# Queue orders of an attention and mixture-of-experts kernel: x sums on VectorE, maxima by transposition, the output projection in two places of a turn

## The diff under test

It reorders the queues of all four compute engines in the turns and in the drain, has VectorE instead of GpSimd form the sums of x for samples 2 to 4, splits the attention's output projection and its addition into two places of a turn, joins two small products of the variance into one, and spreads the weights' maxima by a transposition in place of a matmul. In the diff, `...` marks what is left out.

```diff
         sth = sb("sth", [P, 6])
-        mvh = sb("mvh", [P, 2])
+        mvh = sb("mvh", [P, 3])
+        dh2 = mvh[:, 2:3]
         muh = sb("muh", [P, 1])
-        dh2 = sb("dh2", [P, 1])
         veh = sb("veh", [P, 1])
...
         ps_mu = bank[7][:, 0:1]
-        ps_var = bank[7][:, 1:2]
+        ps_var = bank[7][:, 1:3]
         ps_router = bank[7][:, 16:16 + CT * 2 * E]
...
-            def w_low_sums(n, between=lambda: None):
+            def w_low_sums(n):
                 e, w = n // 3, n % 3
...
                 for n in range(4):
-                    if n == 2:
-                        between()
                     last = nc.gpsimd.tensor_tensor(wfl[e % 2][w][:, WS1 + n], sums_view(e % 2, w)[:, n],
...
             def turn(i, has):
-                if has(4):
+                if has(4) and i < 6:
                     x_sums(i - 4)
...
-                if i >= 2:
-                    (w_sums, w_low_blocks, w_low_sums)[(i - 2) % 3]((i - 2) // 3, deviation)
+                if i in (2, 5):
+                    w_sums((i - 2) // 3, deviation)
+                if i in (3, 6):
+                    w_low_blocks((i - 3) // 3, deviation)
+                if i in (4, 7):
+                    w_low_sums((i - 4) // 3)
+                    deviation()
...
                 inverse_deviation_h(6)
-                x_sums(4)
                 x_low(4)
...
                 nc.scalar.copy(tg[TX], ps_g[q % 2][:]).then_inc(g1_ready, 1)
+                if q > 0:
+                    first_products_up(q)
+
+            def first_products_up(q):
                 act.wait_ge(u_mm["p1"], q + 1)
...
                 since(act, var_mm, i - 1)
-                nc.scalar.activation(dh2[:], ps_mu, ACT.Square, bias=mvh[:, 0:1], scale=-1.0)
+                nc.scalar.activation(dh2, ps_mu, ACT.Square, bias=mvh[:, 0:1], scale=-1.0)
                 since(act, z1_done, i - 1)
...
                                              accum_out=rsum[:, j:j + 1]).then_inc(exp_done, 1)
+                        if j == 1 and i in (3, 6):
+                            w_high_blocks((i - 3) // 3)
+                if has(1):
+                    tx_of(i)
                 if has(2):
...
                     nc.scalar.activation(wrh, wr_raw[:], ACT.Copy, scale=scale[:, NW:NW + 1]).then_inc(wrh_ready, 1)
-                if i == 3:
-                    w_high_sums(0)
-                if i == 6:
-                    w_high_sums(1)
-                if has(1):
-                    tx_of(i)
                 if has(0):
...
                     x_copied(i - 3)
+                if i in (3, 6):
+                    w_high_sums((i - 3) // 3)
+                if has(3):
                     x_high(i - 3)
-                if i == 2:
-                    w_high_blocks(0)
-                if i == 5:
-                    w_high_blocks(1)
...
                 tx_of(8)
+                first_products_up(0)
                 x_copied(5)
...
                 route_inhibition(0)
+                route_weights(0)
                 hid_of(9)
-                route_weights(0)
                 gate11(0)
+                high11(0)
                 normalised_2(9)
-                high11(0)
                 x_high_sums(5)
+                gate22(0)
                 x_copied(6)
+                high22(0)
                 x_high(6)
+                gate21(0)
+                gate12(0)
                 normalised_2(10)
-                gate22(0)
+                high21(0)
+                first_products(1)
+                high12(0)
                 x_high_sums(6)
-                high22(0)
                 x_copied(7)
-                gate21(0)
                 x_high(7)
-                high21(0)
-                gate12(0)
-                first_products(1)
                 x_high_sums(7)
-                high12(0)
                 w_high_down(2)
...
                 dve.wait_ge(var_mm, i - 1)
-                nc.vector.tensor_scalar(veh[:], ps_var, LN_EPS, None, ALU.add).then_inc(veh_ready, 1)
+                nc.vector.tensor_scalar(veh[:], ps_var[:, 0:1], ps_var[:, 1:2], LN_EPS, ALU.add, ALU.add).then_inc(veh_ready, 1)
...
                 dve.wait_ge(sth_done, i)
-                nc.vector.bn_aggr(mvh[:], sth[:]).then_inc(mvh_ready, 1)
-
-            def attention_added(i):
+                nc.vector.bn_aggr(mvh[:, 0:2], sth[:]).then_inc(mvh_ready, 1)
+
+            def attention_added(i, tiles=range(CT)):
                 dve.wait_ge(res_added, (i - 1) * CT)
-                for j in range(CT):
+                for j in tiles:
                     a = acc[:, (i - 2) * CT + j]
...
                     copy_probT(i, 3, has)
+                if has(4) and i >= 6:
+                    x_sums(i - 4)
                 if has(2):
...
                     router_weights_maximum()
-                if i in (1, 4, 7):
-                    weights_maximum((i - 1) // 3)
                 if i == 2:
...
                     statistics_h(i)
+                if has(5):
+                    read_logits(i - 5)
+                if i in (1, 4, 7):
+                    weights_maximum((i - 1) // 3)
                 if i in (2, 5):
...
                     w_in_place((i - 2) // 3)
-                if has(5):
-                    read_logits(i - 5)
+                if has(2):
+                    attention_added(i, (0,))
                 if has(-1) and i != 0:
...
                 if has(2):
-                    attention_added(i)
+                    attention_added(i, (1,))
                     statistics_2(i)
...
                 copy_probT(8, 1, has_of(8))
+                x_sums(4)
                 copy_probT(8, 3, has_of(8))
...
                 variance_h(9)
+                route_distances(0)
+                z_second(9)
                 statistics_2(8)
-                z_second(9)
-                route_distances(0)
-                shift_2(9)
                 sum_w(0)
                 hidden11(0)
+                shift_2(9)
                 attention_added(9)
                 x_sums(5)
+                sum_22(0)
                 statistics_2(9)
-                weights_scale(2)
+                sum_21(0)
+                hidden22(0)
                 shift_2(10)
-                w_in_place(2)
-                read_logits(4)
-                sum_22(0)
-                sum_21(0)
-                x_sums(6)
-                hidden22(0)
                 sum_12(0)
...
                 hidden12(0)
+                read_logits(4)
+                x_sums(6)
+                weights_scale(2)
                 sum_u2(1)
+                w_in_place(2)
                 x_sums(7)
...
                 sum_w(q)
-                if q == 2:
-                    route_zone(1)
                 if q == 3:
...
                 if q == 2:
+                    route_zone(1)
                     route_top(M1)
...
                 product(q, 0, "p1", ps_g[q % 2], True, g_mm)
+                if q > 0:
+                    products1_up(q)
+
+            def products1_up(q):
                 if q % 4 == 0:
-                    pe.wait_ge(wl_ready, e * 3 + 2)
+                    pe.wait_ge(wl_ready, q // 4 * 3 + 2)
                 since(pe, u21_ready, q)
...
                 pe.wait_ge(mu_ready, i - 1)
-                nc.tensor.matmul(ps_var, mean_w[:], mvh[:, 1:2], start=True, stop=False)
-                nc.tensor.matmul(ps_var, mean_w[:], dh2[:], start=False, stop=True).then_inc(var_mm, 1)
+                nc.tensor.matmul(ps_var, mean_w[:], mvh[:, 1:3], start=True, stop=True).then_inc(var_mm, 1)
...
-            def attention_out(i, has):
+            def attention_out(i, has, tiles=range(CT)):
                 pe.wait_ge(hid_ready, i - 1)
-                for j in range(CT):
+                for j in tiles:
                     if has(0) and j == 0:
...
                 since(pe, w_scaling, 5 * n - 4)
-                nc.tensor.matmul(ps_max(n), am[:, n:n + 1].broadcast_to([P, P]), ident[:], start=True, stop=True) \
-                    .then_inc(am_spread, 1)
+                nc.tensor.transpose(ps_max(n), am[:, n:n + 1].broadcast_to([P, P]), ident[:]).then_inc(am_spread, 1)
...
                 pe.wait_ge(wr_am, 1)
-                nc.tensor.matmul(ps_max_router, am[:, NW:NW + 1].broadcast_to([P, P]), ident[:], start=True, stop=True) \
-                    .then_inc(wr_spread, 1)
+                nc.tensor.transpose(ps_max_router, am[:, NW:NW + 1].broadcast_to([P, P]), ident[:]).then_inc(wr_spread, 1)
...
                     values(i)
+                if has(2):
+                    attention_out(i, has, (0,))
                 if has(3):
...
                     spread_router_maximum()
+                if has(2):
+                    attention_out(i, has, (1,))
                 if i in (1, 4, 7):
                     spread_maximum((i - 1) // 3)
-                if has(2):
-                    attention_out(i, has)
...
                 attend(8, has_of(8))
+                products1_up(0)
                 router(8)
...
```

(8 more changed lines are left out.)

## What the kernel has to compute

```python
x = x + tanh(g_xattn) * xattn(layernorm(x), ctx)      # x, ctx: (8, 256, 512)
x = x + tanh(g_ffn) * ffn(layernorm(x))

def xattn(in1, in2):                 # per sample
    theta = (theta_w @ in2).T + theta_b              # 512 x 128
    phi = phi_w @ in1 + phi_b                        # 128 x 512
    p = softmax(theta @ phi)                         # 512 x 512
    t = (p @ ((g_w @ in1).T + g_b)).T                # 128 x 512
    h = relu((t - mean(t)) * rsqrt(var(t) + eps) * gamma + beta)   # over all of t
    return out_w @ h + out_b + in2

def ffn(x):                          # 8 experts, 512 x 512 weights
    w = golden_weights(sigmoid(x @ Wr / temperature))
    return sum(w[..., e] * ((silu(x @ Wg[e]) * (x @ Wu[e])) @ Wd[e]) for e in range(8))
```

## Where the time went without the edit

| what | value |
|---|---|
| median of 3 runs | 1099.96 us (1099.84 to 1100.76) |
| profiled execution, its own time | 1100.4 us |
| its span in the trace | 1098.5 us |
| TensorE matmul busy | 1074.1 us (98%) |
| VectorE, ScalarE, GpSimd busy | 642.0, 428.7, 493.0 us |
| mean granted clock of TensorE | 0.997 |

### Profiler output for the unedited kernel

One profiled execution on the slowest core, in us unless ns is written; L12 is line 12 of the kernel. 1 busy time (PEld: TensorE's weight loads), 2 busy tenths in 40 slices (PEclk: granted clock), 3 DMA queues, 4 the chain that ended last, 5 costly groups with the idle time before them and its releaser, 6 DMA issues.

```text
span 1098.5 us, 13724 instructions
## 1 busy us (share of the span) xinstructions
PE 1074.1 (98%) x5078; PEld 516.2 (47%) x5078; DVE 642.0 (58%) x1108; ACT 428.7 (39%) x637; POOL 493.0 (45%) x460
## 2 busy tenths in 40 slices
PE   9998988899999999999999999999999999999999
PEld 6555554344444444444444444444444444444444
DVE  4878767787645554556455545555555555554444
ACT  4687764444314432433233423333233314432221
POOL 3379884556316631554135522563166316631111
PEclk9999999999999999999999999999999999999999
DMA  6121100111101110001001110111011101100112
GB/s 211 40 90 64 41 18 1 39 39 39 39 1 39 39 39 1 11 29 42 36 1 39 39 39 1 39 39 39 1 39 39 39 1 39 39 1 1 39 38 77
DMA packets 22209, 39.68 MB, mean 36 GB/s; under 512 B 2688, under 2 KB 3584, under 8 KB 22144
## 3 DMA queue, kind: packets, MB, share of 16 engines
q1 hardware_dynamic: 21008, 38.29, 10.5%
q10 hardware_dynamic: 1136, 0.53, 0.2%
HBM read 34.62 MB, written 4.19 MB: 35 GB/s over the span
## 4 chain that ended last, share of the span: by engine, by line
PE 85%; DVE 6%; POOL 3%; issue 2%; ACT 2%; DMA 1%; SPq 0%; DVEq 0%; POOLq 0%; ACTq 0%
PE bank L1376 16%; PE bank L1379 16%; PE bank L1378 16%; PE bank L1449 10%; PE bank L1448 10%; PE bank L1447 10%; PE bank L1525 1%; PE bank L1572 1%; PE bank L1536 1%; POOL xl L461 1%; PE bank L1485 1%; PE bank L1489 1%; PE bank L1514 1%; DMA tiles<-in_ctx_dram 1%; POOL wset L500 1%
## 5 line engine op out<-in xcount | busy, mean ns | idle before, releaser
L1376 PE MATMUL bank<-xh,wset 128*128 128x512 f16 x896 | 340.2, 380 | 7.3 <-DVE tiles L1001 1.9
L1378 PE MATMUL bank<-xl,wset 128*128 128x512 f16 x896 | 340.1, 380 | 0.0
L1379 PE MATMUL bank<-xh,wset 128*128 128x512 f16 x896 | 339.9, 379 | 0.0
L517 POOL TENSOR_TENSOR slot_l<-tiles,slot_h 128x512 f16<-128x512 f32 x128 | 148.2, 1158 | 420.3 <-ACT slot_h L681 420.1
L681 ACT CAST slot_h<-tiles 128x512 f16<-128x512 f32 x128 | 79.1, 618 | 395.6 <-PE bank L1449 164.1
L1447 PE MATMUL bank<-wset,slot_h 128*128 128x512 f16 (+1 forms) x516 | 194.7, 377 | 0.6 <-POOL slot_l L517 0.6
L1448 PE MATMUL bank<-wset,slot_h 128*128 128x512 f16 (+1 forms) x516 | 194.7, 377 | 0.0
L1449 PE MATMUL bank<-wset,slot_l 128*128 128x512 f16 (+1 forms) x516 | 194.7, 377 | 0.0
L1295 DVE SCALAR_TENSOR_TENSOR acc<-bank,coef,acc 128x512 f32<-128x512 f32 x127 | 94.8, 750 | 152.0 <-PE bank L1449 151.1
L1001 DVE TENSOR_TENSOR tiles<-bank,tiles 128x512 f32<-128x512 f32 x160 | 110.3, 689 | 80.6 <-PE bank L1379 43.5
L1004 DVE SCALAR_TENSOR_TENSOR tiles<-bank,h_scale,tiles 128x512 f32<-128x512 f32 x160 | 119.6, 747 | 57.9 <-PE bank L1379 57.3
(11 more groups left out here) (169 smaller groups left out, 1133.9 us busy)
## 6 DMA issues: line engine op xcount, KB each, us to landing
raw<-in_L_ffn_Wg_dram SPq DMA_DIRECT2D x8, 1024.0 KB, 5.2
raw<-in_L_ffn_Wu_dram SPq DMA_DIRECT2D x8, 1024.0 KB, 5.1
raw<-in_L_ffn_Wd_dram SPq DMA_DIRECT2D x8, 1024.0 KB, 5.2
tiles<-in_ctx_dram SPq DMA_DIRECT2D x8, 512.0 KB, 3.6
out_dram<-acc SPq DMA_DIRECT2D x15, 256.0 KB, 2.0
acc<-in_x_dram SPq DMA_DIRECT2D x7, 512.0 KB, 5.9
acc<-in_x_dram ACTq DMA_DIRECT2D x1, 512.0 KB, 4.3
wset<-in_L_xattn_ln_gamma_dram SPq DMA_DIRECT2D x1, 256.0 KB, 3.9
```

The source lines that it names most:

```text
L517: nc.gpsimd.tensor_tensor(slot_l[:, o], of, slot_h[:, o], ALU.subtract).then_inc(hl_ready, 1)
L1376: nc.tensor.matmul(ps[:], a, xh[:, form_x, k, tok], start=(fresh and k == 0), stop=False, skip_group_check=True)
L1378: nc.tensor.matmul(ps[:], a, xl[:, form_x, k, tok], start=False, stop=False, skip_group_check=True)
L1379: last = nc.tensor.matmul(ps[:], b, xh[:, form_x, k, tok], start=False, stop=(k == 1), skip_group_check=True)
```

## Forecast, written ahead of the run

TensorE was taken to bound the kernel almost everywhere, with about 10 us idle ahead of about 250 us; 3.5 us from the turns and 3.5 us from the drain made 7 us: 1093.0 us, 8 times in 10 between 1086.0 and 1099.0.

## Timing with the edit

The kernel needs nearly the same time, 0.35% less.

| | before | after |
|---|---|---|
| median | 1100.3 us (1099.18 to 1102.66) | 1096.44 us (1094.82 to 1097.58) |
| ratio | | 0.9965 (0.9955 to 0.9975) |
| profiled execution, its span | 1100.4, 1098.5 us | 1095.99, 1094.1 us |
| mean granted clock of TensorE | 0.997 | 0.995 |

The change makes the kernel 3.9 us faster (2.8 to 5.0). The line of busy times and instructions on the profile's page says in which form: before, then after.

A forecast was written before the change was run, and what follows sets the result against it.

The forecast's parts named there:

- Nothing large is removed: Whole change: one product fewer per variance, maxima as transpositions, four subtractions moved to VectorE; the gain must come from order.
- The turns were to gain 3.5 us: Attention turns: earlier logits and half an output projection ahead of the mean, with some clock, give 5 us, 3.5 kept.
- Both waits (3.7 and 1.3 us): Turns: the mean's product on TensorE waits 3.7 us for the router's logits to be read, 1.3 us for the statistics.
- will end the next wait: Turns: VectorE, busy 34.16 of 40.11 us, and GpSimd, 36.15, limit the gain, so 3.5 of 5 us is kept.
- the strongest way to the other side: Earlier attention addition delays the next turn's projections 0.7 us in seven turns, drain only swaps waits: about 1104 us.
- Some clock was to be won back: Turns: four output projections after long waits lost 1.7 us to the lower clock level; some of it returns.
- The drain was to gain 3.5 us: Drain: two groups of products go ahead of the transposition waiting 4.4 us for the normalised rows; 3.5 us kept.
- the 26 us of the drain: Drain, last attention steps interleaved with the first expert's products: TensorE busy 21.03 of 26.45 us, 5.4 us idle.

## Looking back

### Why the prediction was right in direction, near in the drain by other waits, and wrong in the turns and in the small products

The kernel became 3.9 us faster (ratio 0.9965, 0.9955 to 0.9975), and the main cause of the net gain is two small edits to TensorE's own work: joining the two products of the variance, and spreading the maxima by a transposition. Those two edits alone made the kernel before 2.2 us faster (1.2 to 3.1); the whole change without them was 0.8 us faster, with no difference inside its interval. The new queue orders nearly cancel: the drain's alone gave 3.1 us, the turns' alone cost 1.9 us. The three parts add up to 3.4 us, which agrees with 3.9 us within their intervals of about 1 us each way. The forecast, 1093.0 us and 7 us of gain, lay the right way and 3.4 us too far.

- **"Nothing large is removed", and so nothing was put into the sum for it.** This step failed. A spread took TensorE 0.325 instead of 0.437 us, 25 times, and a variance 0.57 instead of 0.79 us, 8 times: 4.6 us of work. From 300 to 1000 us TensorE has no gaps to hide such work, and 2.0 to 2.1 us of it came off the experts' time in both pairs of traces, with the old orders and with the new: that is the 19 spreads from 275 us on, at 0.112 us each. Of the other 2.5 us, ahead of the experts where TensorE waits, 0.1 us shows in the measured gain with the old orders (2.2 us) and 1.0 us with the new ones (3.1 us), which the intervals of about 1 us don't tell apart. The Trainium skill's page "Perfetto Trace Analysis", section "Transposes", asks for the transpose operation in place of a standard matmul, since special logic skips the arithmetic; the trace agrees, with one instruction of 0.27 us for two.
- **The turns were to gain 3.5 us, as VectorE reads the logits earlier and half an output projection covers the statistics.** This step failed in its sum. Both waits (3.7 and 1.3 us) did vanish, but the new turn orders alone made the kernel 1.9 us slower (0.9 to 2.9), with 7.5 us of other waits in the turns: for the normalised rows, for theta, for the first weight's maximum. In their trace the turn of sample 5 is 2.6 us shorter, those of samples 1 and 7 are 1.3 and 3.0 us longer. The forecast had said that VectorE and GpSimd "will end the next wait" and priced that at 1.5 us; it cost the whole gain and more. It had also read one wait wrongly: 1.8 of the 3.7 us lay in the turn of sample 6, where VectorE scaled no weight but sat idle for 2.15 us until ScalarE's copy brought the input of the statistics, and read the logits right behind them.
- **The wait for the normalised rows had been named as the strongest way to the other side.** It came true in the traces: the addition of the attention's first half ahead of the next normalisation makes the projections wait 1.4, 0.9 and 0.5 us in three turns. The kernel as a whole was still not slower.
- **Some clock was to be won back.** That failed. Before, four output projections of the turn of sample 5 ran at the lower level, 1.2 GHz (3.48 us for 1.82 us); after, four scores of the last turn did (3.48 us for 1.88 us). In both cases a wait of about 2 us stood right ahead, but such a wait does not always bring the lower level: with the new turn orders alone the same four scores took 1.95 us behind a wait of 1.96 us. The mean granted clock of the profiled executions went from 0.997 to 0.995, where 0.001 is about 1.1 us of the span (an estimate, for an engine that is busy all the time).
- **The drain was to gain 3.5 us, with two groups of products ahead of the transposition that waited 4.4 us.** The size held, the path did not, and so the nearness is partly luck. The drain's orders alone gave 3.1 us (2.1 to 4.1), and that wait fell to 0.8 us, but two new ones took its place: a router now waits 4.6 us for logits which VectorE reads only after scaling a weight matrix and forming four x sums, and a transposition of the probabilities waits 2.5 us. What TensorE got back are three waits of the first expert's products that the forecast did not name, 5.0 us together: 1.7 us for GpSimd's low parts of the weight's sums, 1.7 and 1.6 us for what ScalarE makes of earlier products. Two of the three lay outside the 26 us of the drain whose idle time the forecast had counted. This is read from the traces; no run put a single move of the drain back.

What is not settled: which of the moves in the turns costs the 1.9 us, and how much of the 2.5 us of small work ahead of the experts comes off. The spans of the two traces put the small edits alone at 3.5 us; the profiled execution of before was 0.7 us above and that with the small edits 0.5 us below the median of its runs, which makes up the 1.3 us to the measured 2.2 us.

Moving one more copy on ScalarE in the changed kernel took away the 2.2 us wait for theta and shortened the last turn from 22.2 to 20.1 us, and the time stayed (1096.57 against 1096.44 us): the turn before rose by 1.3 us, and the drain's granted clock fell from 0.95 to 0.92. A wait in such a net of queues has no price of its own.

### What to carry to other kernels

Where one engine is busy all the time in most of the span, count the change's effect on that engine's instructions first, small ones too, times how often they run. Here what came off in the stretch without gaps came off the time in full (2.1 us), and of the 2.5 us that came off among waits at most 1 us can be seen. Waits that several engines hand round are priced only by trying the order as a whole: half a dozen waits of 1 to 4 us vanished in the traces and others of about the same sum came up. In the turns of samples 4 to 6, where TensorE, VectorE and GpSimd are each over 80% busy after the change, the removal of 5.0 us of waits shortened the turns by 3.4 us, and the turns of samples 1 and 7 gave back more than that. And where a forecast of a stage comes out, look whether the waits it named are the ones that went.

### What the hardware showed beside that

VectorE's x sums take two very different times. Here are those of sample 6, with GpSimd idle, and those of sample 7, 6 us later with GpSimd at work (VectorE, then GpSimd, in the changed kernel):

```profile
186.16 0.41 DVE L953 TENSOR_TENSOR wset<-wset 128x256 f32<-128x256 f32 x1
...
192.40 1.22 DVE L953 TENSOR_TENSOR wset<-wset 128x256 f32<-128x256 f32 x1
193.55 1.37 DVE L954 TENSOR_TENSOR wset<-wset 128x256 f32<-128x256 f32 x1
194.84 0.88 DVE L956 TENSOR_TENSOR wset<-wset 128x256 f32<-128x256 f32 x1
195.76 1.26 DVE L958 TENSOR_TENSOR wset<-wset 128x256 f32<-128x256 f32 x1
```

```profile
191.21 3.42 POOL L515 TENSOR_TENSOR slot_l<-tiles,slot_h 128x512 f16<-128x512 f32 x2
194.60 0.84 POOL L456 TENSOR_TENSOR xl<-wset,xh 128x256 f16<-128x256 f32 x1
195.41 1.33 POOL L457 TENSOR_TENSOR xl<-wset,xh 128x512 f16<-128x512 f32 x1
```

The subtraction of 0.41 us takes 0.88 to 1.37 us, and GpSimd's two subtractions 3.42 us where one takes 1.17 us in the mean of the span: both engines lose. (The first of the two began beside VectorE's scaling of a weight.) Before the change VectorE formed the sums of sample 7 too, at a time when GpSimd was idle, in 0.42 us each; the new order brought the overlap. The router's wait of 4.6 us contains all four of these sums, which at 0.41 us each would have made it about 3 us shorter (an estimate). The Trainium skill's page "SBUF — State Buffer", section "Who interferes with whom", says that VectorE and GpSimd hold a shared port pair by an exclusive lock; the trace agrees in so far as both slow down while they overlap.

It is not always VectorE that loses. Of the sums that the change moved there, three of sample 2 ran at 0.41 us each (the fourth took 0.72 us) beside GpSimd's scaling of a residual, and it was that instruction which took 1.49 us instead of 0.76 us. So before work is moved from GpSimd to VectorE, look at what GpSimd will be running beside it.
